# One-hot operands of the inverse permutation: one two-operation tensor_scalar per column instead of a wide compare on VectorE and a product on GpSimd

**Profile.** How to read it: one execution, slowest core, us unless ns; L and a number is a source line. 1 busy time by engine, 2 the same in 40 slices (tenths; PEclk the granted TensorE clock), 3 DMA queues, 4 the chain that set the end, 5 groups by cost and what they waited for, 6 DMA issues and landing times.

```text
span 574.6 us, 11030 instructions
## 1 busy us (share of the span) xinstructions
PE 441.0 (77%) x2935; PEld 380.8 (66%) x2935; DVE 280.8 (49%) x1026; ACT 287.3 (50%) x706; POOL 247.9 (43%) x257
## 2 busy tenths in 40 slices
PE   3599999464999999999910473968995398989991
PEld 2266769464999999999910352756885287777781
DVE  6977347886344444544403353245158335445440
ACT  3384665941566666666510111031628176767760
POOL 2630000065444444454357777600003357777752
PEclk9799899555899999999965578879985589999996
DMA  6900000030122222222284111203024622222220
GB/s 179 291 0 2 0 1 2 1 148 14 48 66 64 73 65 64 64 64 64 56 254 137 51 53 52 54 0 74 1 58 84 114 60 80 65 78 67 70 57 1
DMA packets 46396, 38.46 MB, mean 67 GB/s; under 512 B 7085, under 2 KB 41146, under 8 KB 46112
## 3 DMA queue, kind: packets, MB, share of 16 engines
q1 hardware_dynamic: 38928, 21.94, 13.9%
q0 software_dynamic: 7440, 16.19, 11.2%
HBM read 24.99 MB, written 13.57 MB: 67 GB/s over the span
## 4 chain that ended last, share of the span: by engine, by line
PE 47%; POOL 14%; DMA 13%; DVE 12%; issue 10%; ACT 1%; POOLq 1%; DVEq 0%; SPq 0%; ACTq 0%
PE bank L717 13%; PE bank L708 11%; POOL ws L492 10%; DMA xg<-rows,src 9%; PE bank L687 5%; PE bank L567 4%; PE bank L701 3%; PE bank L611 3%; DMA rows<-xd 2%; PE bank L579 2%; POOL result L524 2%; PE bank L645 2%; PE bank L624 1%; DVE stats L1060 1%; PE bank L596 1%
## 5 line engine op out<-in xcount | busy, mean ns | idle before, releaser
L517 POOL DMA_INDIRECT xg<-rows,src x110 | 108.5, 986 | 97.7 <-PE bank L701 45.8
L717 PE MATMUL bank<-ws,hidden 128*128 128x128 f32 x880 | 122.2, 282 | 0.0
L708 PE MATMUL bank<-xgT,hidden 128*128 128x128 f32 x880 | 119.9, 281 | 0.1
L708 PEld LDWEIGHTS bank<-xgT,hidden 128*128 128x128 f32 x880 | 110.5, 197 | 0.5 <-issue 0.5
L717 PEld LDWEIGHTS bank<-ws,hidden 128*128 128x128 f32 x880 | 107.6, 193 | 3.3
L508 POOL TENSOR_TENSOR xpad_lo<-xpad_lo,signed_id 128x576 fp32r<-128x576 f32 (+1 forms) x12 | 20.3, 1692 | 150.2 <-DVE xpad_lo L1186 150.2
L492 POOL DMA_INDIRECT ws<-by_slot,pos_i x64 | 61.1, 954 | 29.1 <-issue 19.2
L957 ACT ACTIVATE hidden<-w 128x512 f32 x110 | 70.0, 637 | 5.2 <-issue 3.3
L1353 DVE TENSOR_SCALAR y<-bank,wt 128x128 f32<-128x128 f32 x71 | 24.9, 351 | 81.5 <-PE bank L717 81.5
L947 ACT ACTIVATE hidden<-bank 128x512 f32<-128x512 f32 x71 | 42.4, 597 | 44.4 <-PE bank L708 44.4
L942 ACT ACTIVATE hidden<-bank,b_cols 128x128 f32<-128x128 f32 x156 | 44.6, 368 | 29.8 <-PE bank L708 29.7
(11 more groups left out here) (167 smaller groups left out, 683.1 us busy)
## 6 DMA issues: line engine op xcount, KB each, us to landing
w<-in_L_ffn_W SPq DMA_DIRECT2D x16, 512.0 KB, 6.2
by_slot<-y SPq DMA_DIRECT2D x71, 64.0 KB
rows<-xd SPq DMA_DIRECT2D x4, 1040.0 KB, 6.9
X<-in_x SPq DMA_DIRECT2D x8, 256.0 KB, 5.4
rows<-X SPq DMA_DIRECT2D x2, 1024.0 KB, 7.5
xg<-rows,src POOLq DMA_INDIRECT x110
ws<-by_slot,pos_i POOLq DMA_INDIRECT x64, 2.5
result<-y,to POOLq DMA_INDIRECT x39, 2.3
```

Of the source, the lines that this page charges most:

```text
L517: pool.indirect_dma_start(out=xg[t.u][:, 0:ROWS[l]], out_offset=None, in_=rows[l], in_offset=bass.IndirectOffsetOnAxis(ap=src[t.u][:, 0:1] ...
L708: ins = pe.matmul(to_, w1_tile[t.r][:, k * P:(k + 1) * P], xgT[t.r][:, :], start=True, stop=True)
L717: ins = pe.matmul(p_y[t.r][:, 0:P], hT[t.r][:, k * P:(k + 1) * P], w2_tile[t.r][:, k, :], start=(k == 0 and not l), stop=(k == FC - 1))
```

**Starting point.**

- time, median of 3 runs: 576.89 us (576.35 to 576.97)
- the profiled execution's own time: 577.11 us
- its span in the trace: 574.6 us
- mean granted TensorE clock: 0.856 of full speed
- busy, PE / DVE / ACT / POOL: 441.0 / 280.8 / 287.3 / 247.9 us

**Task.**

```python
def reference(x, ...):
    x = x + _L0_conv_ref(_ln_c(x), ...)            # linear attention over the channels of an image
    t = _to_tokens(x)
    t = t + _L0_ffn_ref(_ln_t(t), Wg, W1, W2)      # top 2 of 8 experts, silu, 128 -> 512 -> 128
    x = _from_tokens(t, x)
    x = x + _L1_conv_ref(_ln_c(x), kernel, bias)   # 3 x 3 convolution in 8 groups
    t = _to_tokens(x)
    t = t + _L1_ffn_ref(_ln_t(t), Ws, bs, W1, b1, W2, b2)   # top 1 of 8 experts, gelu, times its probability
    return _from_tokens(t, x)
```

**Change tried.** Each set's tile one-hots are made by eight tensor_scalar instructions of VectorE, one for each column of pairs, which compare and then multiply with the token number, both scalars read for each partition from SBUF. GpSimd's products and their semaphore are gone. VectorE's slot one-hots are made by eight tensor_scalar instructions too, with one comparison each. ScalarE's slot one-hots and TensorE's products stay as they were.

```diff
@@ -217,7 +217,7 @@
         router_averaged, router_ready = sem("router_averaged"), sem("router_ready")
         logits_done, hot_ready, rank_done = sem("logits_done"), sem("hot_ready"), sem("rank_done")
         gap_ready, gap_exp, rows_ready, rows_stored = sem("gap_ready"), sem("gap_exp"), sem("rows_ready"), sem("rows_stored")
-        at_ready, in_tile_ready = sem("at_ready"), sem("in_tile_ready")
+        in_tile_ready = sem("in_tile_ready")
         places_ready, distance_ready = sem("places_ready"), sem("distance_ready")
         in_slot_ready = {"D": sem("in_slot_ready_D"), "A": sem("in_slot_ready_A")}
         pairs_used, exp_tab_ready = sem("pairs_used"), sem("exp_tab_ready")
@@ -498,15 +498,6 @@
                     pool.memset(xp[:, 0:NT + 2:NT + 1, :, :].bitcast(F32), 0.0).then_inc(padding, 1)
                     pool.memset(xp[:, 1:NT + 1, :, 0:NT + 2:NT + 1].bitcast(F32), 0.0).then_inc(padding, 1)
 
-            def number(l):
-
-                n, m = SLOTS[l] * ALL // 8, COLUMNS[l]
-                for i in range(n):
-                    pool.wait_ge(at_ready, l * SLOTS[0] * ALL // 8 + i + 1)
-                    cells = in_tile[i % 2][:, :, 0:m]
-                    ids = signed_id[:, :, :].rearrange("p k t -> p (k t)")[:, 8 * i:8 * i + 8, None]
-                    pool.tensor_tensor(cells, cells.bitcast(F32), ids.to_broadcast([P, 8, m]), ALU.mult).then_inc(in_tile_ready, 1)
-
             def mixture(l):
                 def step(part, t):
                     if part == "gather":
@@ -544,7 +535,6 @@
             pool.wait_ge(attn_loaded, 48)
             for s in range(HALVES):
                 add_bias(s, bout_bc, "attn")
-            number(0)
             mixture(0)
             pool.wait_ge(exp_tab_ready, 1)
             clear_padding()
@@ -552,7 +542,6 @@
             for s in range(HALVES):
                 for g in range(4):
                     fetch_choices(s, g)
-            number(1)
             mixture(1)
 
 
@@ -1178,16 +1167,20 @@
                 n = SLOTS[l] * ALL // 8
                 used = l * SLOTS[0] * ALL // 8
 
-                flat_slot, flat_tile = (x[:, :, :].rearrange("p k t -> p (k t)") for x in (at_slot, at_tile))
+                flat_slot, flat_tile, flat_id = (x[:, :, :].rearrange("p k t -> p (k t)") for x in (at_slot, at_tile, signed_id))
                 for i in range(n):
                     if i >= 2:
                         v.wait_ge(pairs_used, used + i - 1)
-                    r = slice(8 * i, 8 * i + 8)
-                    v.tensor_tensor(in_tile[i % 2][:, :, 0:m], slot_no[:, None, 0:m].to_broadcast([P, 8, m]),
-                                    flat_tile[:, r, None].to_broadcast([P, 8, m]), ALU.is_equal).then_inc(at_ready, 1)
+                    for u in range(8):
+                        c = slice(8 * i + u, 8 * i + u + 1)
+                        ins = v.tensor_scalar(in_tile[i % 2][:, u, 0:m], slot_no[:, 0:m], flat_tile[:, c], flat_id[:, c],
+                                              ALU.is_equal, ALU.mult)
+                    ins.then_inc(in_tile_ready, 1)
                     if slot_maker(i) == "D":
-                        v.tensor_tensor(in_slot(i), slot_no[:, None, :].to_broadcast([P, 8, P]),
-                                        flat_slot[:, r, None].to_broadcast([P, 8, P]), ALU.is_equal).then_inc(in_slot_ready["D"], 1)
+                        for u in range(8):
+                            c = slice(8 * i + u, 8 * i + u + 1)
+                            ins = v.tensor_scalar(in_slot(i)[:, u, :], slot_no[:, :], flat_slot[:, c], None, ALU.is_equal)
+                        ins.then_inc(in_slot_ready["D"], 1)
                     if i == l ^ 1:
                         weights(l)
                 tall = [P, m, E]
```

**Outcome.** Slower: a run takes 1.2% more time than it did.

The changed kernel takes 585.08 us (583.42 to 585.70) against 576.93 for the kernel before in the same comparison: a ratio of 1.0125, 95% interval 1.0091 to 1.016. 582.3 was forecast, with 578.8 to 586.0 as the range.

A forecast was written before the change was run, and what follows sets the result against it. VectorE was taken as sole limit of layer 0's tables, the rows' store as layer 1's. 576.9 + 4.0 (layer 0) + 1.6 (layer 1) = 582.5 us; 582.3 was named, 8 times in 10 between 578.8 and 586.0.

The forecast's parts named there:

- Layer 0, forecast 4.0 us: Layer 0's inverse-permutation tables: VectorE's added short instructions make the inverse read near 140.5 us instead of 136.4, about 4 later.
- the relief from GpSimd: Removing GpSimd's products ends one hop per set and the interference that stretched VectorE's 576-column compare from 0.76 to 1.73 us.
- TensorE and ScalarE kept up: In layer 0's tables VectorE becomes the sole limit, while TensorE and ScalarE keep up; no size of its own.
- Layer 1, forecast 1.6 us: Layer 1's first set takes 3.3 us instead of about 1.7, so the rows' store starts and lands 1.6 us later.
- the cost of one short instruction: VectorE's tensor_scalar in both layers: 0.123 us fixed plus columns, so about 0.25 us at 128, 0.20 at 72, 0.165 at 40.
- The other side: Two columns a cycle or half the fixed cost (0.19 and 0.15 us): kernel about 575.8 us; faster given 0.08.

The follow-up runs named there:

- the second profile of the changed kernel: The unaltered changed kernel run once more, in a second comparison with the kernel before: 583.01 against 577.38 us, ratio 1.0104 (1.0063 to 1.0146).

**Why the prediction was right, and which step was off.**

**The main cause.** The changed kernel is slower because VectorE, which now sets the pace of layer 0's tables alone, got more to do: 112 short instructions there instead of 14 wide ones. A set with VectorE's slots takes it 3.39 us instead of the 1.8 of its own wide compares. In the kernel before, the pace was set by the round from VectorE's compare to GpSimd's product, TensorE's matmuls and the next compare; three products of 2.07 us lay on its chain of waits (start, length, what), here the first:

```profile
119.92 2.07 POOL xpad_lo L508
...
122.13 1.91 PE bank L673 x8
...
124.06 0.77 DVE xpad_lo L1186
```

The tables (from the start of the first one-hot to the reading of the inverse) took 23.63 us with that round and take 27.18 now. With compare, product and slots all wide and all on VectorE the tables took 22.28 us and the kernel 575.01 us against 575.17 for the kernel before. So neither GpSimd's absence nor the product's place costs the time; the short instructions do. With only the slots' compare wide again the tables took 24.61 us, so of the 4.90 us between the two forms 2.57 are the slots' and 2.33 the tiles'.

**Layer 0, forecast 4.0 us.** The trace has 3.6 (the inverse is read at 140.01 us, 136.40 before; 140.5 was forecast). With the change in layer 0 alone the kernel took 0.92% more (interval 0.57 to 1.27%), 4.9 us between the medians. The forecast that the relief from GpSimd would give back something held: the compare that took 1.73 us beside GpSimd's product takes 0.76.

TensorE and ScalarE kept up, as forecast: between its one-hots of layer 0 VectorE waited for TensorE once, for 0.20 us.

**Layer 1, forecast 1.6 us, by way of the store of the rows and not of the inverse.** The store's transfer starts 1.71 us later behind the first one-hot. With layer 1 alone changed the kernel took 0.31% more (0.06 to 0.57%), and the transfer landed after 12.43 us as before. With the gate weights made ahead of the first set's slots, the first gather came 1.41 us sooner although the inverse came no sooner.

**The mis-sized term: the cost of one short instruction.** The prediction took the 0.255 us of a layer norm's tensor_scalar (128 columns, two scalars from SBUF), charged its columns at the 1.03 ns of the wide tensor_tensor and called the other 0.123 us fixed. It then priced the slots' instruction, which has one scalar, the same. The chain of the changed kernel gives the two forms back to back in one set:

```profile
129.35 1.82 DVE xpad_lo L1176 x8
131.16 1.57 DVE xpad_hi L1182 x8
```

From one instruction's start to the next that is 0.228 us for 72 columns with two scalars from SBUF (0.20 forecast) and 0.196 us for 128 columns with one (0.25 forecast). More columns cost less here, so the fixed part and the scalars decide. With the layer norm's 0.255 us for 128 columns and two scalars, 56 columns are worth 0.027 us, 0.49 ns each, half of what was assumed. Layer 1's tiles of 40 columns agree; in the timeline of the changed kernel eight of them take 1.68 us from start to start, 0.210 each, so that 32 columns more cost 0.018 us, 0.55 ns each:

```profile
449.66 1.78 DVE L1176 TENSOR_SCALAR xpad_lo<-slot_no,at_tile,signed_id 128x40 fp32r<-128x40 f32 x8
...
451.34 1.66 DVE L1182 TENSOR_SCALAR xpad_hi<-slot_no,at_slot 128x128 fp32r<-128x128 f32 x8
```

What is left is about 0.19 us fixed with two scalars and 0.13 with one. The two prices were wrong in opposite directions: 48 slots came to 9.4 us instead of 12.0 and 64 tiles to 14.6 instead of 12.8, together 24.0 against 24.8. That the total was right is in part luck: the two errors cancel.

The Trainium skill, "VectorE: DVE Perf Modes", section "The perf-mode tier table", states that tensor_scalar on fp32 in SBUF runs at two elements a cycle and tensor_tensor at one. The trace agrees: 0.49 ns a column for the first, 1.03 ns for the second (0.76 us at 576 columns, 1.22 at 1024). The Trainium skill, "Vector Engine (DVE) Microarchitecture Reference", section 5.2, gives about 75 ns per instruction once the queue's overlap is taken off, beside the columns. By that, a 72-column tensor_scalar would cost an estimated 0.11 us and the slots 0.14; the measured 0.228 and 0.196 are higher, and the measurement decides. With constants in place of the scalars from SBUF the trace agrees with the estimate. Behind the reading of the inverse the changed kernel has two such instructions of 72 columns, L1196 with one comparison and L1197 with a comparison and a multiplication, the latter's two operations being those of the tiles' one-hots:

```profile
140.28 0.20 DVE L1196 TENSOR_SCALAR is_first<-tab 128x72 f32<-128x72 f32 x1
140.39 0.19 DVE L1197 TENSOR_SCALAR tab<-tab 128x72 f32<-128x72 f32 x1
140.50 0.23 DVE L1198 SCALAR_TENSOR_TENSOR tab<-tab 128x72 f32<-128x72 f32 x1
```

Each takes 0.11 us to the next one's start, with one operation or two, against 0.228 with two scalars from SBUF. So the second operation cost nothing, and the scalars did.

**The other side as the prediction had it.** Two columns a cycle was named as a way to a gain. The rate did turn out so, and for the slots so did its price (0.196 us against 0.19). The gain did not come, because the tiles' instruction cost 0.228 us and not 0.15: the fixed part of a two-scalar instruction, 0.19 us, is larger than was thought.

**The distance between 5.3 and 8.2 us.** The prediction's terms add up to 582.5 us, 0.2 above the 582.3 it names, and no term stands for these 0.2. Layer 0's tables and layer 1's later store explain 3.6 + 1.7 = 5.3 us in the traces; the first comparison measured 8.2 between the medians and the second 5.6. The interval of the first ratio, 5.2 to 9.2 us, just includes the 5.3. The same two terms, read from each kernel's own trace, give a ratio of 1.004 with only the slots wide (1.0048 measured), 0.999 with everything wide on VectorE (0.9987), and 1.006 for the changed kernel with layer 1's gate weights made earlier (1.0073).

The first pair of profiles lies further apart, 584.0 us of span against 574.6, and part of the rest lies in stretches that the change does not touch. One is TensorE's stretch with the second half's first convolution and the logits, in windows of the kernel before and of the kernel after (start and end, length, busy times of PE, PEld, DVE, ACT and POOL, then granted clock, DMA share and GB/s):

```profile
401.00:414.87 13.87, 13.09 (x82) 10.88 (x81) 1.56 (x5) 9.50 (x22) 0.00 (x0) 1.00 0.02 4
```

```profile
405.10:420.40 15.30, 14.52 (x81) 12.31 (x80) 1.57 (x6) 9.43 (x22) 0.00 (x0) 0.89 0.06 9
```

The same matmuls took 1.43 us longer at a granted clock of 0.89, where part of the stretch ran at 1.2 and not 2.4 GHz. The 32 logits matmuls in it took 4.66 us against 3.63. They took 3.63 us in the second profile of the changed kernel and 4.66 in the kernel with wide products, which was no slower than the kernel before; so this does not belong to the change. Nor does all of it go one way: from the end of these windows to layer 1's first one-hot the kernel before was the slower one, by 0.7 us (22.51 against 21.82). The slower transfer of the rows is 1.4 us; a profile with layer 1 alone changed had it as short as before, 12.43 us, and what made it longer stays open. Another 1.5 us lie in layer 1's mixture, from the first gather to the end (122.08 us against 120.61), at the same granted clock of 0.92, and 0.5 between layer 0's first gather and these windows. No run tells what caused these; in the second profile of the changed kernel layer 1's mixture took 121.18 us.

**What to carry to other kernels.**

Merging two operations into one tensor_scalar did not pay here, because it could be had only with short instructions: at 72 columns a two-scalar instruction cost 0.228 us, while the wide compare and the wide product of eight such columns cost together 1.47 us, 0.184 us for each. The slots' split merged nothing, and yet it cost 2.57 us of the tables; with it undone the kernel was 0.48% slower than before and not 1.0 to 1.3%. Before work is moved to spare an engine, ask which engine will set the pace then: taking 20.8 us off GpSimd removed a hop, but put 11.8 us on VectorE, part of them on the path. And when two prices are drawn from one measured duration, look for a second length of the same operation, as the rate of another operation need not hold for it.

**What the runs showed that was not expected.**

- A scalar read from SBUF has a price of its own: beside its columns a tensor_scalar took some 0.07 us with constants alone (0.11 us at 72 columns), 0.13 with one scalar from SBUF and 0.19 with two, about 0.06 for each.
- VectorE and GpSimd took turns in the kernel before. Its timeline in the first set:

```profile
113.61 2.06 POOL L508 TENSOR_TENSOR xpad_lo<-xpad_lo,signed_id 128x576 fp32r<-128x576 f32 x1 [76.50 <-DVE xpad_lo L1186]
114.58 1.70 DVE L1186 TENSOR_TENSOR xpad_lo<-slot_no,at_tile 128x576 fp32r<-128x576 f32 x1
```

GpSimd's product, 1.15 us long when VectorE is idle, starts beside VectorE's slot compare (113.45 to 114.67 us) and ends at 115.67, 1.00 us behind that compare's end. VectorE's next compare, 0.76 us long by itself, starts at 114.58 and ends at 116.28, 0.61 us behind the product's end. Each looks held until the other is done. With all of the work on VectorE the tables were 1.35 us shorter than with it shared. The Trainium skill, "SBUF — State Buffer", section "SBUF: two separate sides", states that the two engines share a pair of ports under an exclusive lock; the two lines above agree with it.
